# An image loop with two state buffers, the norm's W1 projection at the end of the step, and its pair differences opening the next step

## The chip, the cores and the metric

The kernel runs on 1 core of a Trainium2 chip. The metric is the device time of one execution in microseconds. Before the change it is 3559.36, the median of 3 runs (3549.56 to 3570.86). A core has TensorE (PE, matrix multiplies into PSUM), VectorE (DVE), ScalarE (ACT), GpSimd (POOL) and SyncE (SP, which issues transfers). Each works through its own program in order, and the programs meet only at semaphores: an instruction whose semaphore is not there yet holds everything behind it on its engine.

## What is computed

64 images of 64 channels by 256 steps go through an audio tower of three parts. All of the reference that matters here, shortened:

```python
def tok(enc_output, ...):                     # per image: 80 x 512 out
    x = relu(batchnorm(upsample2(enc)))       # 64 x 512
    for l in range(4):
        y1, y2 = split(conv1d(x, conv_ws[l]) + conv_bs[l])        # 5 taps
        c = soft_sign(cond_ws[l] @ repeat(enc, 2) + cond_bs[l])
        x = sigmoid(y1) * (y2 + c) + x
    return out_w @ x + out_b

def attn(x, ...):                             # per image: 80 tokens of 512
    xn = layernorm(x) * gamma + beta
    h = xn @ W1.T                             # 80 x 128
    pair = relu(h[:, None] - h[None] + b1)    # 80 x 80 x 128
    pair = relu(pair @ W2.T + b2)
    sim = pair @ W3.T + b3                    # 80 x 80, diagonal set to 0
    mask = top 8 of each row of sim
    qkv = xn @ Wqkv.T + bqkv
    return x + (softmax(q k' / sqrt(2) + mask) v) @ Wout.T + bout

h = tok(x); h = h + attn(layernorm(h)); h = h + ffn(layernorm(h))
```

The third part, a feed-forward stage with routed experts and a shared expert, follows the loop over images. The change does not touch it.

## The kernel before, in words

`tokens_and_attention` holds one program for each engine. Its unit is a step. Step b does three things side by side for three images: the token stage of image b (`tok`), the pair network of image b-1 (`prs`) and the attention of image b-2 (`att`). `schedule` (L173) runs two steps ahead of a loop, 31 rounds of two steps in it, and two behind. Nothing reorders the work: what stands in an engine's `step` function, in that order, is what the engine does.

*Token stage.* The state `xs` of an image is one buffer of 128 partitions by 516: the upper half is the state shifted by one column, so that a matmul over 128 rows takes two of the convolution's taps. A layer is two matmuls of 512 columns from `xs` (L296) and a third from `xc` (L301), which holds the fifth tap and, in its lower half, the condition. ACT takes the gate, a tanh (`gate`, L442). DVE multiplies and adds to the state (`conv_out`, L583 and L586). ACT copies the new state into the upper half of `xs` and into `xc` (`top_copy`, L448 and L450). Then the next layer can start. Behind layer 3, PE upsamples the next image (`upsample`, L286), as soon as `conv_out` has read Y, and multiplies by `tok_w` (L377). ACT writes h (L508). DVE takes the norm: `bn_stats`, POOL's power for the reciprocal deviation, then xn (L682). The upsampled next image goes into `xs` (`upsampled`, L430) behind that, and PE runs layer 0 of the next image at the end of the step (L387), with the four transposes of xn (`turn`, L316) between its second and third matmul. ACT copies the transposed xn with gamma and beta into xnT (L526).

*Conditions.* PE multiplies `cond_w` (`start`, L279) into C, ACT takes the absolute value (`absolute`, L409), DVE adds 1, takes two reciprocals of 256 columns (`recip`, L563 and L565) and multiplies (`soften`, L572); ACT spreads the result over two columns each into `xc` (`condition` and `spread`, L417), one instruction for each layer.

*Pair network.* A step opens on PE with W1 (L345) and the q, k, v projection (L349) of the image whose xnT was written at the end of the step before. ACT copies the first to hT (L471). DVE takes the differences of all pairs in 8 chunks of 800 columns (`diff`, L596), ACT makes them positive (`pair_relu`, L455), PE multiplies each chunk by W2 (`chunk`, L325), ACT makes that positive (`relu`, L462), and PE multiplies four chunks at a time by W3 (`third`, L338). ACT copies the similarities out as `sim_rows` (L520).

*Attention.* SP stores `sim_rows` to memory (L220) and gathers it back as 80 by 80 with four transfers (L225). POOL masks the diagonal (L261). DVE takes the eight largest and their places (L610, L613). SP stores the places and reads them back to all partitions (L214, L216). DVE makes the picks (L625), PE picks keys and values (L365), DVE forms the scores (L634 to L644), ACT their exponential (L498), DVE the sums, the weighted values and the quotient (L652 to L665), PE turns (L381) and projects (L390), and DVE writes h1 (L692), which SP stores (L231).

The change's lines are the `step` functions of PE, ACT and DVE, `layer` (L289), `upsampled` (L421), and the buffer `xs` (L92).

Of the kernel before, what the change touches and what calls it, by code (L numbers as in the profile page):

```python
# [13 lines left out]
LN_EPS = 1e-5  # L14
# [21 lines left out]
def tokens_and_attention(nc, t, later=()):  # L36
# [16 lines left out]
    with ExitStack() as ctx:  # L53
# [38 lines left out]
        xs = sb("xs", [128, PAD])  # L92
# [177 lines left out]
        def _(pe):  # L270
# [18 lines left out]
            def layer(l, b, e, between=None):  # L289
# [3 lines left out]
                if l == 0:  # L293
                    pe.wait_ge(xc_top, L * b + 1)
                for m in range(2):
                    pe.matmul(Y[:, 0:D], conv_w[:, l, m, :], xs[:, 2 * m:2 * m + D], start=(m == 0), stop=False)  # L296
# [7 lines left out]
            def step(n, o, tok, prs, att):  # L304
# [36 lines left out]

                if prs:
                    pe.wait_ge(xnT_done, p + 1)
                    for k in range(KD):
                        mm = pe.matmul(X[:, KD * S:KD * S + S], w1[:, k, :], xnT[:, k, :],  # L345
                                       start=(k == 0), stop=(k == KD - 1))
                    mm.then_inc(hT_psum, 1)
# [20 lines left out]
                chunk(4)  # L368
                conv_layer(3)
                chunk(5)  # L370
                chunk(6)
                if tok:
# [4 lines left out]
                    pe.matmul(C[0:S, 0:D], tok_w[:, :], xs[0:CC, 2:2 + D], start=True, stop=True).then_inc(tok_done, 1)  # L377
# [14 lines left out]
            def first(n, o):  # L392
                start(n, o)
                upsample(n, o)
                layer(0, 0, 0)
                pe.wait_ge(soft_done, 1)
                start(n, o + 1)
# [5 lines left out]
        def _(act):  # L403
# [17 lines left out]
            def upsampled(n, o, part):  # L421

                b, e = 2 * n + o, o % 2
                act.wait_ge(up_done, b + 1)
                y = Y[:, :].rearrange("p (s t) -> p t s", s=2)
                dst, q, sig = {"top": (xs[0:CC, 2:2 + D], slice(0, CC), x_top),
                               "bottom": (xs[CC:, 1:1 + D], slice(CC, 2 * CC), x_bot),
# [3 lines left out]
                               bias=up_shift[q, :], scale=up_scale[q, :]).then_inc(sig, 1)  # L431

            def step(n, o, tok, prs, att):
# [4 lines left out]

                def gate(l):
                    if tok:  # L440
                        act.wait_ge(conv_done, L * b + l + 1)
                        act.activation(th[CC:, :], Y[0:CC, 0:D], ACT.Tanh, bias=gate_b[:, l:l + 1],  # L442
                                       scale=0.5).then_inc(th_done, 1)

                def top_copy(l):
                    if tok:
                        act.wait_ge(x_bot, 5 * b + l + 2)
                        act.activation(xs[0:CC, 2:2 + D], xs[CC:, 1:1 + D], ACT.Copy).then_inc(x_top, 1)  # L448
                        if l + 1 < L:
                            act.activation(xc[0:CC, e, l + 1, 0:D - 2], xs[CC:, 3:1 + D], ACT.Copy).then_inc(xc_top, 1)  # L450
# [17 lines left out]
                gate(0)  # L468
                if prs:
                    act.wait_ge(hT_psum, p + 1)  # L470
                    act.activation(hT[:, :], X[:, KD * S:KD * S + S], ACT.Copy).then_inc(hT_done, 1)  # L471
# [5 lines left out]
                if tok:  # L477
                    absolute(n, o + 1)
                    condition(n, o, [L - 1])
                top_copy(0)  # L480
                pair_relu(0, 1)
                pair_relu(1, 2)
                gate(1)
                relu(0)
                pair_relu(2, 3)
                relu(1)
                pair_relu(3, 4)
                top_copy(1)
                relu(2)
                relu(3)  # L490
                pair_relu(4, 6)
                gate(2)
                top_copy(2)
                relu(4)
                pair_relu(6, 8)
                if att:
                    act.wait_ge(exp_in, a + 1)
                    act.activation(prob[:, :, :], score[:, :, :], ACT.Exp, scale=HD ** -0.5).then_inc(exp_done, 1)  # L498
                gate(3)
                relu(5)  # L500
                relu(6)
                top_copy(3)
                spread(0)
                if tok:
                    act.wait_ge(tok_done, b + 1)
# [3 lines left out]
                relu(7)  # L509
                if tok:  # L510
                    upsampled(n, o + 1, "top")
                    act.wait_ge(x_top, 5 * b + 5)
# [1072 lines left out]
```

## Time and profile before

| | |
|---|---|
| median of 3 runs | 3559.36 us (3549.56 to 3570.86) |
| the profiled execution's own time | 3542.47 us |
| its span, from the first to the last instruction | 3539.5 us |
| busy in the span: PE, DVE, ACT, POOL | 3148.7, 2219.8, 1985.3, 341.9 us |
| mean granted TensorE clock | 0.945 of full |

The span is what the views cover; the execution's own time is 3 us longer. Times in the views are microseconds from the span's start. A timeline row gives an instruction's start and duration, its engine and line, what it writes and reads, and in brackets the engine's idle time before it and what ended that. Matmuls are pipelined and a row can hold several (x4), so a row's duration on PE runs from its first start to its last end. The granted clock of TensorE is 1.00 at 2.4 GHz and 0.50 at 1.2 GHz, a value between them a stretch with both. The loop over images lies between about 20 and 2180 us, the feed-forward stage behind it.

### The profile page before, as it was taken

How to read it: one execution, taken by the hardware profiler on the slowest of the kernel's cores; microseconds unless marked ns; L12 is line 12 of the kernel's file. 1: busy time of each engine (PE TensorE's matmuls, PEld its weight loads, DVE VectorE, ACT ScalarE, POOL GpSimd, SP SyncE). 2: the span in 40 equal slices, each digit the busy share in tenths (PEclk: the TensorE clock that was granted, in tenths of full speed). 3: DMA queues.
4: the chain of work that ended last, by engine and by line, in shares of the span. 5: the costliest groups of instructions: out<-in, count | busy, mean ns of one | idle time of the engine just before them, and what ended most of it. 6: DMA issues, size and time to landing. Idle time of an engine off the chain costs nothing. (4 is left out here: it accounts for less than half of the span.)

```text
span 3539.5 us, 45425 instructions
## 1 busy us (share of the span) xinstructions
PE 3148.7 (89%) x13030; PEld 1764.5 (50%) x13031; DVE 2219.8 (63%) x3980; ACT 1985.3 (56%) x3227; POOL 341.9 (10%) x578
## 2 busy tenths in 40 slices
PE   5888888888888888888888886959999899999998
PEld 2333333333333333333333332955555578888886
DVE  4788777788788788888878875563332233344334
ACT  4888777788788888887888874203332211111111
POOL 0000000000000000000000000202222211112111
PEclk9999888999999999999999997559999999999999
DMA  4000000000000000000000001603433312113111
GB/s 131 21 20 17 23 15 23 17 20 23 20 18 23 20 20 20 23 20 17 23 20 17 23 20 45 210 10 127 133 128 107 111 65 104 60 60 109 68 60 48
DMA packets 105814, 180.55 MB, mean 51 GB/s; under 512 B 28954, under 2 KB 42603, under 8 KB 105260
## 3 DMA queue, kind: packets, MB, share of 16 engines
q1 hardware_dynamic: 92332, 135.96, 11.6%
q0 software_dynamic: 13440, 44.05, 3.8%
q8 instruction: 24, 0.39, 0.0%
q14 instruction: 18, 0.15, 0.0%
HBM read 112.17 MB, written 67.80 MB: 51 GB/s over the span
## 5 line engine op out<-in xcount | busy, mean ns | idle before, releaser
L296 PE MATMUL Y<-xs,conv_w 128*128 128x512 f32 x1028 | 537.8, 648 | 128.2 <-ACT xs L448 112.4
L325 PE MATMUL Z<-pair,w 128*64 128x400 f32 x2048 | 439.7, 529 | 91.3 <-ACT pair L455 91.3
L596 DVE TENSOR_TENSOR pair<-hT 128x800 f32<-128x800 f32 (+1 forms) x384 | 481.5, 1281 | 4.3 <-ACT hT L471 0.4
L455 ACT ACTIVATE pair<-pair,vectors 128x800 f32<-128x800 f32 (+1 forms) x384 | 445.9, 1177 | 1.9 <-DVE pair L596 0.4
L296 PEld LDWEIGHTS Y<-xs,conv_w 128*128 128x128 f32 x1028 | 183.8, 199 | 420.8 <-ACT xs L448 212.2
L1419 ACT ACTIVATE region<-ffn_GU 128x512 f32<-128x512 f32 x80 | 47.9, 599 | 534.9 <-PE ffn_GU L1367 485.6
L462 ACT ACTIVATE r<-Z,vectors 128x400 f32<-128x400 f32 x512 | 289.6, 590 | 43.1 <-PE Z L325 33.4
L325 PEld LDWEIGHTS Z<-pair,w 128*64 128x64 f32 x2048 | 113.9, 137 | 391.6 <-ACT pair L455 231.1
L1454 DVE TENSOR_TENSOR ffn_hid_lo<-region,ffn_hid_hi 128x512 fp32r<-128x512 f32 x80 | 55.4, 693 | 373.9 <-ACT ffn_hid_hi L1429 373.9
L301 PE MATMUL Y<-xc,conv_w 128*128 128x512 f32 x514 | 266.9, 601 | 0.0
L1188 PE MATMUL ffn_RGU<-region,ffn_x_T 128*128 x704 | 258.2, 489 | 1.5 <-ACT ffn_x_T L1212 1.5
L1365 PE MATMUL ffn_GU<-ffn_x_hi,ffn_w_hi 128*128 128x512 f32 x640 | 253.4, 396 | 1.4 <-DVE ffn_x_lo L1437 1.4
L1366 PE MATMUL ffn_GU<-ffn_x_lo,ffn_w_hi 128*128 128x512 f32 x640 | 253.7, 396 | 0.0
L1367 PE MATMUL ffn_GU<-ffn_x_hi,ffn_w_lo 128*128 128x512 f32 x640 | 253.4, 396 | 0.0
L583 DVE SCALAR_TENSOR_TENSOR gated<-th,Y 64x512 f32<-64x512 f32 x256 | 177.1, 692 | 105.8 <-ACT th L442 101.9
L448 ACT ACTIVATE xs<-xs 64x512 f32<-64x512 f32 x256 | 161.0, 629 | 141.9 <-DVE xs L586 138.8
L565 DVE RECIPROCAL cabs<-cabs 128x256 f32<-128x256 f32 x130 | 227.7, 1752 | 4.2
L692 DVE TENSOR_TENSOR h<-G,hx 80x512 f32<-80x512 f32 x64 | 44.0, 687 | 284.9 <-PE G L390 284.9
L442 ACT ACTIVATE th<-Y,gate_b 64x512 f32<-64x512 f32 x256 | 174.2, 680 | 59.1 <-PE Y L301 54.4
L264 POOL TENSOR_TENSOR rstd<-veps,minus_half 80x2 f32<-80x2 f32 x64 | 45.1, 704 | 1576.0 <-DVE veps L676 1576.0
L417 ACT ACTIVATE xc<-soft,vectors 64x512 f32<-64x512 f32 x259 | 186.1, 719 | 11.1 <-DVE soft L572 4.6
L1220 ACT ACTIVATE ffn_h_T<-ffn_RHP 96x256 f32<-96x256 f32 x88 | 33.4, 380 | 277.0 <-PE ffn_RHP L1177 277.0
(193 smaller groups left out, 5414.8 us busy)
## 6 DMA issues: line engine op xcount, KB each, us to landing
y_d<-ffn_y SPq DMA_DIRECT2D x88, 256.0 KB, 2.4
sim_d<-sim_rows SPq DMA_DIRECT2D x64, 200.0 KB, 1.9
idx_all<-idx_d SPq DMA_DIRECT2D x64, 200.0 KB, 2.5
h_d<-h SPq DMA_DIRECT2D x64, 160.0 KB, 2.0
ffn_h_in<-h_d SPq DMA_DIRECT2D x40, 256.0 KB, 2.8
xn_d<-ffn_xn SPq DMA_DIRECT2D x40, 256.0 KB, 2.1
region<-xn_d SPq DMA_DIRECT2D x10, 1024.0 KB, 9.4
region<-h_d SPq DMA_DIRECT2D x10, 1024.0 KB, 11.5
```

The lines of the kernel that those rows point to most:

```text
L296: pe.matmul(Y[:, 0:D], conv_w[:, l, m, :], xs[:, 2 * m:2 * m + D], start=(m == 0), stop=False)
L301: pe.matmul(Y[:, 0:D], conv_w[:, l, 2, :], xc[:, e, l, :], start=False, stop=True).then_inc(conv_done, 1)
L325: mm = pe.matmul(Z[c % 2][PG * m:PG * m + PG, 0:CW], w2[:, :], pair[:, c, :, HALF * m:HALF * m + HALF], start=True, stop=True)
L417: act.activation(xc[CC:, e, l, :].rearrange("p (t s) -> p t s", s=2), soft[q, l // 2, :].unsqueeze(2).to_broadcast([CC, T, 2]), ACT.Identi ...
L455: act.activation(pair[:, lo:hi, :, :], pair[:, lo:hi, :, :], ACT.Relu, bias=b1).then_inc(pair_done, hi - lo)
L462: act.activation(r2[:, c, :], Z[c % 2][:, 0:CW], ACT.Relu, bias=b2).then_inc(r2_done, 1)
L565: dve.reciprocal(cabs[:, q], cabs[:, q]).then_inc(recip_done, 1)
L596: dve.tensor_tensor(pair[:, lo:hi, :, :].rearrange("p c i j -> p (c i) j"), hT[:, CH * lo:CH * hi].unsqueeze(2).to_broadcast(shape), hT[:, ...
L1188: mm = pe.matmul(GU[q][:, 0:2 * I], xT[:, q, k, :], eg_w[:, k, bass.ds(e, 1), :].squeeze(1), start=(k == 0), stop=(k == KD - 1))
L1365: pe.matmul(out, a_hi, b_hi, start=first, stop=False)
L1366: pe.matmul(out, a_hi, b_lo, start=False, stop=False)
L1367: return pe.matmul(out, a_lo, b_hi, start=False, stop=final)
```

## The change

`xs` becomes two buffers, one for the images of even number and one for the odd. So the next image's upsampled state can be written while tok_w still reads the old one. The order of the work in a step changes on three engines:

- Layer 0 of image b+1, with the transposes of xn in it, runs on PE between chunks 6 and 7 of step b. Its gate, `conv_out` and copies are at the end of step b too, no longer at the start of step b+1.
- The W1 projection of image b follows chunk 7 in step b, and ACT copies hT at the end of step b. The pair differences open step b+1 on DVE, and their relus open it on ACT. The q, k, v projection stays in step b+1, behind chunk 1.
- The picks run behind layer 3 instead of ahead of chunk 4, and upsampling and tok_w ahead of chunks 5 and 6. The conditions' matmuls of image b+1 move from step b-1 to step b, behind chunk 0.
- On DVE, `conv_out` of each layer, the norm and the conditions stand at other places, as below. Differences 4 and 5 are still one instruction, but made positive by two.

The diff, cut to its core:

```diff
-        xs = sb("xs", [128, PAD])
+        xs = sb("xs", [128, 2, PAD])
...
+                conv_layer(1)
+                chunk(0)
+                if tok:
+                    at_least(pe, h_done, b)
+                    start(n, o + 1)
+                chunk(1)
                 if prs:
-                    pe.wait_ge(xnT_done, p + 1)
-                    for k in range(KD):
-                        mm = pe.matmul(X[:, KD * S:KD * S + S], w1[:, k, :], xnT[:, k, :],
...
-                conv_layer(1)
-                chunk(0)
-                chunk(1)
+                conv_layer(2)
                 chunk(2)
                 chunk(3)
-                conv_layer(2)
                 third(0)
+                chunk(4)
+                conv_layer(3)
...
+                chunk(5)
+                chunk(6)
+                if tok:
+                    layer(0, b + 1, 1 - e, turn)
                 chunk(7)
+                if tok:
+                    pe.wait_ge(xnT_done, b + 1)
+                    for k in range(KD):
+                        mm = pe.matmul(X[:, KD * S:KD * S + S], w1[:, k, :], xnT[:, k, :],
...
-                if tok:
-                    pe.wait_ge(h_done, b + 1)
-                    start(n, o + 2)
                 third(1)
-                if tok:
-                    layer(0, b + 1, 1 - e, turn)
```

ACT's new order of a step, from the added lines of the diff: `pair_relu` 0 and 1, `gate(1)`, `relu(0)`, `pair_relu` 2, `top_copy(1)`, `relu(1)`, `absolute`, `condition` of layer 2, `pair_relu` 3 and 4, `gate(2)`, `relu` 2 and 3, `top_copy(2)`, `condition` of layer 3, `pair_relu` 5, `relu(4)`, hx, `gate(3)`, `pair_relu` 6 and 7 in one, `top_copy(3)`, `upsampled` twice, h, `spread(0)`, `relu(5)`, the exponential, `relu(6)`, `spread(1)`, xnT, `gate(0)` of the next image, `relu(7)`, hT, aoT, `top_copy(0)` of the next image, sim_rows.

DVE's: differences 0 to 3, `conv_out(1)`, maxima and places, qkv, differences 4 and 5, cabs and a reciprocal, the picks, `conv_out(2)`, differences 6 and 7, the other reciprocal, soft, `conv_out(3)`, the scores, the fifth tap's copy, the norm's statistics, the exponentials' sum, xn and its coefficients, the weighted values to aon, `conv_out(0)` of the next image, h1.

How the order stands on ACT at the end of a step and the start of the next (sim_rows is the copy of the similarities, hT that of the W1 projection, th the gate), before:

```order
L516 ACTIVATE aoT<-G 64x80 [waits aoT_psum]
L33 REGISTER_ALU [waits w3_done]
L520 ACTIVATE sim_rows<-W,vectors 128x400 [waits sim_out]
L417 ACTIVATE xc<-soft,vectors 64x512 [waits soft_done] x2
L526 ACTIVATE xnT<-X,vectors 128x80 [waits xnT_psum]
L526 ACTIVATE xnT<-X,vectors 128x80 x3
L441 ISA
L442 ACTIVATE th<-Y,gate_b 64x512 [waits conv_done]
L471 ACTIVATE hT<-X 128x80 [waits hT_psum]
L473 ISA
L475 ACTIVATE hx<-h,hx_shift,hx_scale 80x512 [waits h1_done,coef_done]
L408 REGISTER_ALU
```

And after the change:

```order
L434 ACTIVATE th<-Y,gate_b 64x512 [waits conv_done]
L459 ACTIVATE r<-Z,vectors 128x400 [waits w3_done,z_done]
L521 ACTIVATE hT<-X 128x80 [waits hT_psum]
L524 ACTIVATE aoT<-G 64x80 [waits aoT_psum]
L438 ISA
L439 ACTIVATE xs<-xs 64x512 [waits x_bot]
L441 ACTIVATE xc<-xs 64x510
L33 REGISTER_ALU [waits w3_done]
L530 ACTIVATE sim_rows<-W,vectors 128x400 [waits sim_out]
L451 ISA
L452 ACTIVATE pair<-pair,vectors 128x800 [waits diff_done]
```

hT and the two copies of layer 0 have moved from behind sim_rows to ahead of it, and the next step opens with the relu of the pair differences.

On DVE between the end of a step and the maxima (gated and the xs behind it are `conv_out`, pair the differences, h from G and hx is h1), before:

```order
L583 SCALAR_TENSOR_TENSOR gated<-th,Y 64x512 [waits th_done]
L586 SCALAR_TENSOR_TENSOR xs<-gated,xs 64x512 [waits gated_done]
L33 REGISTER_ALU [waits hT_done]
L596 TENSOR_TENSOR pair<-hT 128x800 [waits z_done]
L596 TENSOR_TENSOR pair<-hT 128x800 x2
L609 MEMSET turn 1x1 [waits sim_done]
L610 MAX top<-sim 80x8
L612 MEMSET turn 1x1 [waits top_done]
L613 MAX_INDEX idx<-top,sim 80x8
L596 TENSOR_TENSOR pair<-hT 128x800
L617 TENSOR_TENSOR qkv<-G,bqkv 80x192 [waits qkv_psum]
```

And after the change:

```order
L698 TENSOR_TENSOR h<-G,hx 80x512 [waits h1_free,hx_done,wo_done]
L33 REGISTER_ALU [waits hT_done]
L598 TENSOR_TENSOR pair<-hT 128x800 [waits z_done]
L598 TENSOR_TENSOR pair<-hT 128x800 x3
L580 REGISTER_ALU
L581 SCALAR_TENSOR_TENSOR gated<-th,Y 64x512 [waits th_done]
L584 SCALAR_TENSOR_TENSOR xs<-gated,xs 64x512 [waits gated_done]
L613 MEMSET turn 1x1 [waits sim_done]
L614 MAX top<-sim 80x8
L616 MEMSET turn 1x1 [waits top_done]
L617 MAX_INDEX idx<-top,sim 80x8
L620 TENSOR_TENSOR qkv<-G,bqkv 80x192 [waits qkv_psum]
```

Layer 0's `conv_out` now stands ahead of h1 (not shown), and layer 1's, which stood behind the maxima, ahead of them, behind four differences.

On PE behind layer 3 (Y from xc is the third matmul of layer 3, Z the chunks, G from pick the picks, Y from enc the upsampling, C from xs tok_w), before:

```order
L301 MATMUL Y<-xc,conv_w 128x512 [waits crep_done,xc_top]
L322 REGISTER_ALU
L325 MATMUL Z<-pair,w 64x400 [waits r2_done,pair_done]
L325 MATMUL Z<-pair,w 64x400
L322 REGISTER_ALU
L325 MATMUL Z<-pair,w 64x400 [waits r2_done,pair_done]
L325 MATMUL Z<-pair,w 64x400
L286 MATMUL Y<-enc,up_w 128x256 [waits gated_done]
L286 MATMUL Y<-enc,up_w 128x256
L375 REGISTER_ALU
L376 REGISTER_ALU [waits x_top]
L377 MATMUL C<-xs,tok_w 80x512 [waits soft_done]
```

And after the change:

```order
L299 MATMUL Y<-xc,conv_w 128x512 [waits crep_done,xc_top]
L363 MATMUL G<-qkv,pick 80x128 [waits qkv_done,pick_done]
L363 MATMUL G<-qkv,pick 80x128 x7
L286 MATMUL Y<-enc,up_w 128x256 [waits gated_done]
L286 MATMUL Y<-enc,up_w 128x256
L369 REGISTER_ALU
L370 REGISTER_ALU [waits x_top]
L371 MATMUL C<-xs,tok_w 80x512 [waits soft_done]
L320 REGISTER_ALU
L323 MATMUL Z<-pair,w 64x400 [waits r2_done,pair_done]
L323 MATMUL Z<-pair,w 64x400
L320 REGISTER_ALU
```

The two chunks between layer 3 and the upsampling have moved behind tok_w, and the picks have come to their place.

## Rows read from the trace of the kernel before

**Rows 1.** Stretches (busy us by engine, granted clock, DMA); starts of h (L508): all, three steps, five steps.

```profile
954.00:986.00 32.00, 27.61 (x121) 12.02 (x120) 26.16 (x45) 26.80 (x42) 1.64 (x2) 1.00 0.07 21
...
927.00:930.00 3.00, 3.00 (x8) 0.78 (x9) 2.85 (x10) 1.46 (x3) 0.00 (x0) 0.62 0.00 0
...
L508 ACT ACTIVATE h<-C,vectors x64: 682/683/684, 55.9 to 2143.8; 80x512 f32<-80x512 f32 x64
...
L508 ACT ACTIVATE h<-C,vectors x4: 682/683/683, 1027.6 to 1124.5; 80x512 f32<-80x512 f32 x4
...
L508 ACT ACTIVATE h<-C,vectors x6: 682/682/683, 420.0 to 599.8; 80x512 f32<-80x512 f32 x6
```

**Rows 2.** Timeline, PE of one step: start us, us, engine, line, out<-in, [idle <-releaser].

```profile
1006.25 1.98 PE L296 MATMUL Y<-xs,conv_w 128*128 128x512 f32 x4 [1.62 <-ACT xs L448]
...
1025.01 1.13 PE L286 MATMUL Y<-enc,up_w 64*128 64x256 f32 x4 [0.68 <-DVE gated L583]
...
1026.47 1.08 PE L377 MATMUL C<-xs,tok_w 64*80 64x512 f32 x2 [0.33 <-ACT xs L448]
```

**Rows 3.** Timeline of the same step, ACT, DVE and PE from h to the similarity's rows.

```profile
1000.27 0.44 PE L316 MATMUL X<-ident,xn 80*128 80x80 f32 x4
...
1000.75 1.34 ACT L526 ACTIVATE xnT<-X,vectors 128x80 f32<-128x80 f32 x4
...
1002.12 0.68 ACT L442 ACTIVATE th<-Y,gate_b 64x512 f32<-64x512 f32 x1
...
1005.57 0.63 ACT L448 ACTIVATE xs<-xs 64x512 f32<-64x512 f32 x1
...
1006.74 1.81 ACT L455 ACTIVATE pair<-pair,vectors 128x800 f32<-128x800 f32 x2
...
1009.84 0.69 DVE L583 SCALAR_TENSOR_TENSOR gated<-th,Y 64x512 f32<-64x512 f32 x1 [0.43 <-ACT th L442]
...
1023.11 0.42 ACT L498 ACTIVATE prob<-score 80x256 f32<-80x256 f32 x1 [0.76 <-DVE score L644]
...
1025.71 0.59 DVE L652 TENSOR_REDUCE psum_<-prob 80x32 f32<-80x256 f32 x1
...
1026.37 0.72 ACT L417 ACTIVATE xc<-soft,vectors 64x512 f32<-64x512 f32 x1
...
1028.42 0.59 ACT L462 ACTIVATE r<-Z,vectors 128x400 f32<-128x400 f32 x1
...
1030.32 0.54 DVE L682 TENSOR_SCALAR xn<-h,mv,rstd 80x512 f32<-80x512 f32 x1 [0.19 <-POOL rstd L264]
```

**Rows 4.** The similarity's trip: page, store's landing; timeline, gathers (SP) and mask (POOL).

```profile
sim_d<-sim_rows SPq DMA_DIRECT2D x64, 200.0 KB, 1.9
...
1001.08 2.60 SPq L225 DMA_DIRECT2D sim_in<-sim_d  x4
...
1005.16 0.71 POOL L261 TENSOR_TENSOR sim<-sim_in,off_diag 80x80 f32<-80x80 f32 x1 [7.14 <-DMA sim_in<-sim_d]
```

**Rows 5.** Timeline, DVE from the maxima to differences 6 and 7.

```profile
1007.56 0.23 DVE L610 MAX8 top<-sim 80x8 f32<-80x80 f32 x1
...
1009.06 0.35 DVE L617 TENSOR_TENSOR qkv<-G,bqkv 80x192 f32<-80x192 f32 x1
...
1011.29 1.83 DVE L596 TENSOR_TENSOR pair<-hT 128x1600 f32<-128x1600 f32 x1
...
1015.78 1.81 DVE L596 TENSOR_TENSOR pair<-hT 128x1600 f32<-128x1600 f32 x1
```

**Rows 6.** Timeline, ACT's rest of the path, and the picks on PE.

```profile
1003.51 0.81 ACT L475 ACTIVATE hx<-h,hx_shift,hx_scale 80x512 f32<-80x512 f32 x1
...
1017.27 1.98 PE L365 MATMUL G<-qkv,pick 80*80 80x128 f32 x16
...
1020.73 1.62 ACT L455 ACTIVATE pair<-pair,vectors 128x1600 f32<-128x1600 f32 x1
...
1028.91 1.56 ACT L430 ACTIVATE xs<-Y,up_shift,up_scale 64x512 f32<-64x512 f32 x2
```

More of the change, by code:

```diff
@@ L431, in upsampled, with gate, top_copy @@
                                bias=up_shift[q, :], scale=up_scale[q, :]).then_inc(sig, 1)
+            def gate(l, b):
+                act.wait_ge(conv_done, L * b + l + 1)
+                act.activation(th[CC:, :], Y[0:CC, 0:D], ACT.Tanh, bias=gate_b[:, l:l + 1],
+                               scale=0.5).then_inc(th_done, 1)
+            def top_copy(l, b, e):
+                act.wait_ge(x_bot, 5 * b + l + 2)
+                act.activation(xs[0:CC, e, 2:2 + D], xs[CC:, e, 1:1 + D], ACT.Copy).then_inc(x_top, 1)
+                if l + 1 < L:
+                    act.activation(xc[0:CC, e, l + 1, 0:D - 2], xs[CC:, e, 3:1 + D], ACT.Copy).then_inc(xc_top, 1)
             def step(n, o, tok, prs, att):
@@ L466, in spread @@
                         condition(n, o + 1, [l])
[L468 to L471, printed above, removed]
+                pair_relu(0, 1)
+                pair_relu(1, 2)
+                if tok:
+                    gate(1, b)
+                relu(0)
+                pair_relu(2, 3)
+                if tok:
+                    top_copy(1, b, e)
+                relu(1)
+                if tok:
+                    absolute(n, o + 1)
+                    condition(n, o, [L - 2])
+                pair_relu(3, 4)
+                pair_relu(4, 5)
+                if tok:
+                    gate(2, b)
+                relu(2)
+                relu(3)
+                if tok:
+                    top_copy(2, b, e)
+                    condition(n, o, [L - 1])
+                pair_relu(5, 6)
+                relu(4)
                 if prs:
@@ L477, in step @@
                 if tok:
[L478 to L494, printed above, removed]
-                pair_relu(6, 8)
[L496 to L503, printed above, removed]
+                    gate(3, b)
+                pair_relu(6, 8)
                 if tok:
+                    top_copy(3, b, e)
+                    upsampled(n, o + 1, "top")
+                    upsampled(n, o + 1, "bottom")
                     act.wait_ge(tok_done, b + 1)
@@ L508, in step @@
                     act.activation(h[:, :], C[0:S, 0:D], ACT.Identity, bias=tok_b).then_inc(h_done, 1)
[L509 to L512, printed above, removed]
[L513 to L520 removed]
+                spread(0)
+                relu(5)
+                if att:
+                    act.wait_ge(exp_in, a + 1)
+                    act.activation(prob[:, :, :], score[:, :, :], ACT.Exp, scale=HD ** -0.5).then_inc(exp_done, 1)
+                relu(6)
                 spread(1)
[L522 removed]
                 if tok:
@@ L528, in step @@
                     ins.then_inc(xnT_done, 1)
+                    gate(0, b + 1)
+                relu(7)
+                if tok:
+                    act.wait_ge(hT_psum, b + 1)
+                    act.activation(hT[:, :], X[:, KD * S:KD * S + S], ACT.Copy).then_inc(hT_done, 1)
+                if att:
+                    act.wait_ge(aoT_psum, a + 1)
+                    act.activation(aoT[0:KQ, :], G[0:KQ, 1, 0:S], ACT.Copy).then_inc(aoT_done, 1)
+                if tok:
+                    top_copy(0, b + 1, 1 - e)
+                if prs:
+                    act.wait_ge(w3_done, 2 * p + 2)
+                    at_least(act, sim_out, 16 * p)
+                    act.activation(sim_rows[:, :], W[:, 0:CW], ACT.Identity, bias=b3).then_inc(sim_rows_done, 1)
             def first(n, o):
                 absolute(n, o)
-                condition(n, o, range(L - 1))
+                condition(n, o, range(L - 2))
                 for part in ("top", "bottom", "fifth"):
                     upsampled(n, o, part)
+                gate(0, 0)
+                top_copy(0, 0, 0)
             schedule(act, step, first)
@@ L606, in step @@
                 diff(2, 3)
+                diff(3, 4)
+                if tok:
+                    conv_out(1, b, e)
                 if att:
@@ L618, in step @@
                                       ALU.add).then_inc(qkv_done, 1)
-                conv_out(1)
                 diff(4, 6)
@@ L696, in first @@
                 soften(n, o)
+                conv_out(0, 0, 0)
                 dve.wait_ge(att_w_in, 16 * 6)
```

109 lines of the change are left out of this document (42 added, 67 removed).

## The prediction

> **What bounds the kernel now.** I read first the busy time by stretches and the starts of h, the copy that ends each image's token stage (L508). Between 954 and 986 us, TensorE at its full 2.4 GHz, PE is busy 27.61 of 32 us, ACT 26.80 and DVE 26.16 [rows 1]: three engines near the same load, none full. h starts 64 times from 55.9 to 2143.8 us; where the clock stays up, three steps take 96.9 us, 32.29 each [rows 1]. So 63 steps at 32.29 make 2034 of the 2088 us between the first and the last h, and **54 us is the bill for the clock**: stretches at 1.2 GHz, such as the one that begins in 927 to 930 (granted 0.62 there), and a run of images from 420 to 600 us that need 35.95 each [rows 1]. The reader is to see that the image loop makes 60% of the time and that its step is a chain through all engines, not one engine's work.
>
> Then the waits of one step. PE stands 1.62 us ahead of layer 1 of the convolution, for the copy of the state into its upper half (ACT L448), then 0.68 ahead of the upsampling and 0.33 ahead of tok_w [rows 2]. The first is where this change works: hT (behind projection W1), hx, cabs and a condition stand on ACT between gate 0 and that copy. Another wait costs nothing today, the similarity's trip through memory. sim_rows' store lands after 1.9 us, the four gathers start then, and POOL's mask starts 4.08 after the first gather's issue and takes 0.71: 6.69 us from sim_rows to the masked sim [rows 4]. POOL ends at 1005.87 and DVE takes the maxima at 1007.56 [rows 4, 5]: **1.69 us to spare**.
>
> **The change, part by part.**
>
> *Two state buffers, layer 0 and W1 in the step before.* No instruction is added on PE or DVE; what moves on PE (W1's matmuls, layer 0, the conditions' matmuls) keeps its length. No DMA is added or moved: after sim_rows SP still has store, gathers, h1's store and the next image's load in this order. So all of the gain must come from waits.
>
> *The wait removed.* Layer 0's gate and copies and hT now stand ahead of sim_rows, and layer 1 opens the step with its state ready: the 1.62 goes. It can't all be kept, since something else closes the loop next.
>
> *The wait that takes its place.* DVE's way to the maxima gets shorter. After the change it has there h1 (a pass over 80x512, taken as long as h's 0.68 [rows 1]), four differences (half of 1.83 each [rows 5], 3.66) and conv_out of layer 1 (1.45, from L583's start at 1009.84 to the next instruction's at 1011.29 [rows 3, 5]): 5.8 together. I put h1's start 0.7 before the end of sim_rows, which stands behind two copies on ACT, while h1 does not. So DVE arrives 5.1 after sim_rows, and the masked sim needs 6.7: **DVE will stand some 1.6 us at the maxima**, and behind it in its queue are qkv, differences 4 to 7, both reciprocals, pick and conv_out of layers 2 and 3. They carry the rest of the step, so the trip comes to lie on the loop's path. I sum this path from h to the next h:
>
> - h 0.68 [rows 1]; condition 0.72, relu 0.59, exponential 0.42, the sum over it 0.59, xn 0.54, turn until xnT starts 0.48 (1000.27 to 1000.75), xnT 1.34, gate 0.68, conv_out 1.45, two copies 1.17 (1005.57 to 1006.74), sim_rows, taken as a relu of the same shape, 0.59 [rows 3]: 9.25.
> - The trip: 6.69 [rows 4].
> - Maxima and index 0.23 each, 0.5 with the hand-off; qkv 0.35; differences 4 and 5, cabs, reciprocal, pick 4.49 (1011.29 to 1015.78, the same order before and after) [rows 5]; conv_out 1.45: 6.79.
> - Copies 1.17, condition 0.72, one pair relu 0.91 (half of 1.81), relu 0.59, gate 0.68 [rows 3]; hx 0.81, a double pair relu 1.62, the two upsampled halves 1.56 [rows 6]; one copy 0.63 [rows 3]: 8.69.
>
> Together 31.42. Neighbours on one engine overlap by up to 0.1 or stand a little apart (two copies of 0.63 would leave ACT at 1006.83, the next starts at 1006.74), and a pass to another engine costs 0.05 (L448's end at 1006.20, PE's start at 1006.25 [rows 2, 3]); over some thirty joints I allow 0.2 more, with 0.3 to either side. **31.6 us a step, 0.69 less than 32.29**, and 0.69 × 64 = 44 us. Ends: 31.3 to 31.9, 63 to 25 us.
>
> *The split pair relu.* Differences 4 and 5 are made positive by two instructions: 1.81 for two of 800 columns against 1.62 for one of 1600 [rows 3, 6], 0.2 more on ACT. The half on the path is in the sum; the other lies in ACT's time ahead of it.
>
> *The rest* (conditions' matmuls and cabs later, hx later, soft earlier, qkv after chunk 1) is hidden by DVE's wait at the maxima, and would cost at most its own duration, 0.35 to 0.81, if that were gone.
>
> *The clock.* It falls where PE has waited 0.68 and 0.33, around upsampling and tok_w [rows 1, 2]. After the change the picks (1.98 [rows 6]) stand between layer 3 and the upsampling, which must wait for gate and the first half of conv_out, 0.68 + 0.69 [rows 3]. So the first wait can go; I let half of it go, as gate may start late, which leaves 0.67 of the 1.01, and two thirds of the bill, 36 us, 18 saved. But third(0) now has only chunks 2 and 3 ahead of it, and will stand about 2 us for relu 3; no row prices what the clock makes of that. Bounds: bill gone (54 saved), or paid in every step (35.95 − 32.29 = 3.66, × 64 = 234, 180 lost). I take 18, since the place of the fall is the row that I have.
>
> Sum: 44 + 18 = 62 less than the profiled execution's 3542.5 (span 3539.5, and 3 around it). The median of the timed runs, 3559.4, lies 17 above it; the gain is taken off the median: **3497**.
>
> *A rule weighed against the row.* The row gives 6.69 us for the trip. The Trainium skill, DMA: Bandwidth & Descriptors, Rules for kernel authors, says that a transfer issued early and waited for late hides its fixed cost, which its section on the anatomy of a DMA puts near 2.0 us. This change does the reverse, moving the wait toward the issue. By the page's figure the trip would take an estimated 2 × 2.0 + 0.7 = 4.7 us, DVE would not wait at the maxima, and the first rival's time would follow; by the row it waits. The row is kept.
>
> **Rivals.**
>
> *The trip stays hidden* (0.10). If DVE does not wait at the maxima, ACT is next: 26.8 of own work, 0.2 for the split relu, and about 3 us of waits that the new order leaves it (for the first difference, for conv_out's state, for the turned xn): 30.0. 2.3 × 64 = 147, and 18 from the clock: 3394. For it: most of the 4.08 is issue of four small gathers. Against: the same four stand there in every step.
>
> *No change* (0.20). The trip, which goes into the step one to one, grows by 0.7, since h1's store and the next load now issue while DVE already waits for the last gather; or ACT's fuller order passes the delay on. Then 32.3 a step: 3559. The Trainium skill, Perfetto Trace Analysis, Identifying the Most-Contended Engine, says to relieve the engine of highest occupancy first; by that rule the time would stay, since the change takes nothing off any engine and adds 0.2 to ACT. Against: PE's wait of 1.62 is in the rows and its cause is moved.
>
> *Slower* (0.14). The clock falls at the new wait of third(0), step after step, as from 420 to 600 us. It decides from a bill of 116 (54 paid now, 44 gained, 18 of measurement), 32 of the 64 steps at 3.66. At 45 steps the bill is 165: 3559 − 44 + 165 − 54 = 3626. For it: the trace shows falls that repeat for five steps. Against: beside most of today's waits of 1.62 the clock holds.
>
> *The change does not do what it says.* If hT came late (its W1 stands behind layer 0, chunk 7 and xnT), the differences would not open the step. By the order hT needs only to end before h1 leaves DVE, which waits for wout behind third(1). A late hT would eat the gain up to its lateness and end near no change; its chance is in that case.
>
> **How the numbers follow.** The forecast, 31.6 a step with the bill reduced, has 0.56: 3497, alone 3460 to 3535 (the sum's ends, the bill from gone to as before). A measurement of this kernel tells about 0.5%, 18 us, from no change. Faster by more: the forecast but for 0.01 on its slow side, and the hidden trip: 0.65. Same: that 0.01, and no change but for 0.02: 0.19. Slower: 0.16. The range, 3442 to 3576, leaves out most of the hidden trip and the falling clock and takes in no change with its own 0.5%.
>
> **What would show it.** Right: three steps between h's near 94.8 us; POOL's masked sim about 6.7 after sim_rows, and DVE idle 1.5 to 2 us ahead of the maxima, released by POOL; PE's 1.62 ahead of layer 1 gone, a wait near 2 us ahead of third(0), for relu 3. Wrong: maxima without a wait and a step near 30; a trip over 7 us; or more stretches at 1.2 GHz than now, which would take the gain whatever the order does.

## The result and the profile after

The changed kernel takes 3460.07 us (median of 4 runs, 3452.91 to 3462.42), the kernel before, run beside it, 3554.46: a ratio of 0.9735, interval 0.9704 to 0.9766. The profiled execution took 3459.0 us against 3542.5 before, 83.5 less. Ratios, here and below, leave out executions more than 1.5% above the fastest of their kernel (one of two_buffers at 3583.36 us, two of after_direct, one of layer0_next_filled at 6504.94, for which nothing on record shows a cause).

First the starts of h (now L503): all 64, then four of them around three steps in which the clock stays up.

```profile
L503 ACT ACTIVATE h<-C,vectors x64: 682/682/684, 56.8 to 2058.4; 80x512 f32<-80x512 f32 x64
...
L503 ACT ACTIVATE h<-C,vectors x4: 682/682/683, 471.2 to 565.6; 80x512 f32<-80x512 f32 x4
```

Then the stretches, with the columns of [rows 1]: the whole loop from the first h to the last, the same three steps, and the next step, in which the clock falls.

```profile
56.80:2058.40 2001.60, 1801.88 (x7585) 784.57 (x7587) 1639.26 (x2811) 1718.39 (x2701) 64.92 (x125) 0.98 0.07 21
...
471.20:565.60 94.40, 84.52 (x365) 36.88 (x363) 78.51 (x136) 81.86 (x129) 3.11 (x6) 1.00 0.07 21
565.60:598.00 32.40, 29.59 (x125) 12.83 (x123) 26.17 (x46) 27.42 (x44) 1.03 (x2) 0.96 0.07 21
```

The loop went from 2087.9 us to 2001.6, 86.3 less; the rest of the program took 3 us more. Three steps take 94.4, **31.47 each instead of 32.29** [rows 1]: 0.82 × 63 = 52 us. 63 steps of 31.47 make 1983, so the bill of the clock is 2002 − 1983 = **19 us instead of 54**: 35 us. Together 87, which is the gain. A step with a fall now costs 32.40 − 31.47 = 0.93, where it was 3.66 in the run of images from 420 to 600 us [rows 1]; 19 us are some twenty such steps.

Now the waits of a step, in the timeline from one h at 1010.55 to the next at 1041.86; rows 2 to 6 hold the same places of before.

```profile
1010.55 0.68 ACT L503 ACTIVATE h<-C,vectors 80x512 f32<-80x512 f32 x1
...
1019.03 1.88 PE L294 MATMUL Y<-xs,conv_w 128*128 128x512 f32 x4
1019.23 0.69 DVE L698 TENSOR_TENSOR h<-G,hx 80x512 f32<-80x512 f32 x1 [1.17 <-PE G L389]
1019.26 0.59 ACT L530 ACTIVATE sim_rows<-W,vectors 128x400 f32<-128x400 f32 x1
1019.84 3.68 DVE L598 TENSOR_TENSOR pair<-hT 128x800 f32<-128x800 f32 x4
...
1021.79 2.60 SPq L225 DMA_DIRECT2D sim_in<-sim_d  x4
...
1025.76 0.35 POOL L261 TENSOR_TENSOR sim<-sim_in,off_diag 80x80 f32<-80x80 f32 x1 [12.58 <-DMA sim_in<-sim_d]
...
1026.16 0.06 DVE L613 MEMSET turn<- 1x1 f32 x1 [1.19 <-POOL sim L261]
...
1031.80 0.88 PE L336 MATMUL W<-r,w 128*32 128x400 f32 x8 [1.06 <-ACT r L459]
...
1032.43 0.69 DVE L584 SCALAR_TENSOR_TENSOR xs<-gated,xs 64x512 f32<-64x512 f32 x1
...
1038.70 1.13 PE L286 MATMUL Y<-enc,up_w 64*128 64x256 f32 x4 [0.27 <-DVE gated L581]
...
1040.36 1.08 PE L371 MATMUL C<-xs,tok_w 64*80 64x512 f32 x2 [0.53 <-ACT xs L439]
...
1041.86 0.68 ACT L503 ACTIVATE h<-C,vectors 80x512 f32<-80x512 f32 x1
```

The reader is to see three things. PE's layer 1 (L294 at 1019.03) has no wait where it had 1.62 [rows 2]. DVE stands 1.19 ahead of the memset that opens the maxima, and POOL's mask releases it. And the path runs as the prediction laid it: h to the end of sim_rows at 1019.85, 9.30; the trip to POOL's end at 1026.11, 6.26; maxima to the end of layer 2's sum (L584) at 1033.12, 7.01; copies to the next h, 8.74; together 31.31, a step a little shorter than the 31.47. Over the loop the two new waits stand as follows in the waits view (waiter, releaser: us in total, times, longest), 300 to 1900 us:

```profile
DVE turn L613 <- POOL sim L261: 66.9, 50, 1.5
PE W L336 <- ACT r L459: 61.6, 51, 1.4
```

That is 1.34 us a step at the maxima and 1.21 ahead of third(0).

### The profile page after: what moved, and what is told of

It is laid out like the page before. It is cut to its first block and busy times, and to the rows that moved or that the text cites. A ratio compares the mean times of both kernels' runs of the same rounds, so it can differ in the third digit from the quotient of the medians.

```text
span 3456.4 us, 45450 instructions
## 1 busy us (share of the span) xinstructions
PE 3131.5 (91%) x13026; PEld 1752.6 (51%) x13027; DVE 2206.7 (64%) x3982; ACT 2021.1 (58%) x3293; POOL 316.6 (9%) x578
## 5 line engine op out<-in xcount | busy, mean ns | idle before, releaser
L294 PE MATMUL Y<-xs,conv_w 128*128 128x512 f32 x1028 | 514.2, 624 | 41.8 <-ACT xs L439 32.7
L452 ACT ACTIVATE pair<-pair,vectors 128x800 f32<-128x800 f32 (+1 forms) x448 | 468.8, 1056 | 79.4 <-DVE pair L598 71.6
L598 DVE TENSOR_TENSOR pair<-hT 128x800 f32<-128x800 f32 (+1 forms) x384 | 468.4, 1259 | 2.0
L323 PE MATMUL Z<-pair,w 128*64 128x400 f32 x2048 | 454.3, 546 | 13.9 <-ACT pair L452 13.9
L294 PEld LDWEIGHTS Y<-xs,conv_w 128*128 128x128 f32 x1028 | 189.9, 198 | 304.7 <-issue 185.5
L336 PE MATMUL W<-r,w 128*32 128x400 f32 x1024 | 112.5, 511 | 79.4 <-ACT r L459 79.4
L584 DVE SCALAR_TENSOR_TENSOR xs<-gated,xs 64x512 f32<-64x512 f32 x257 | 177.5, 691 | 8.7
```

The costliest lines, as they stand in the source:

```text
L294: pe.matmul(Y[:, 0:D], conv_w[:, l, m, :], xs[:, e, 2 * m:2 * m + D], start=(m == 0), stop=False)
L323: mm = pe.matmul(Z[c % 2][PG * m:PG * m + PG, 0:CW], w2[:, :], pair[:, c, :, HALF * m:HALF * m + HALF], start=True, stop=True)
L452: act.activation(pair[:, lo:hi, :, :], pair[:, lo:hi, :, :], ACT.Relu, bias=b1).then_inc(pair_done, hi - lo)
L598: dve.tensor_tensor(pair[:, lo:hi, :, :].rearrange("p c i j -> p (c i) j"), hT[:, CH * lo:CH * hi].unsqueeze(2).to_broadcast(shape), hT[:, ...
```

## The experiments

A stretch row below runs, where nothing else is said, from a kernel's first h to its last, 63 steps; its third figure from the end is the granted clock.

### One part of the change at a time

**two_buffers**: the kernel before, with the second state buffer alone.

```diff
-        xs = sb("xs", [128, PAD])
+        xs = sb("xs", [128, 2, PAD])
-                    pe.matmul(Y[:, 0:D], conv_w[:, l, m, :], xs[:, 2 * m:2 * m + D], start=(m == 0), stop=False)
+                    pe.matmul(Y[:, 0:D], conv_w[:, l, m, :], xs[:, e, 2 * m:2 * m + D], start=(m == 0), stop=False)
...
```

> The kernel before with two state buffers and nothing else: the order of every engine stays. Theory (the gain is waits that the new order removes): a step of 32.3 us as before, and the time within 0.5% of 3554. Rival (the second buffer itself frees a wait, the upsampled image's write behind tok_w): steps shorter by up to 0.4, 25 us faster.

3547.05 us, ratio 0.9967 (0.9927 to 1.0007): no change. The buffer only permits the moves.

**w1_next_step**: the changed kernel with W1's matmuls and the copy hT back at the start of the next step.

```diff
+                if prs:
+                    pe.wait_ge(xnT_done, p + 1)
+                    for k in range(KD):
+                        mm = pe.matmul(X[:, KD * S:KD * S + S], w1[:, k, :], xnT[:, k, :],
+                                       start=(k == 0), stop=(k == KD - 1))
+                    mm.then_inc(hT_psum, 1)
                 conv_layer(1)
                 chunk(0)
...
-                if tok:
-                    pe.wait_ge(xnT_done, b + 1)
...
```

> The changed kernel with W1's matmuls and the copy hT back at the start of the next step. Theory (the loop is closed by the similarity's trip, and DVE stands at the maxima for 1.2 us behind h1 and four differences): hT may come up to 1.2 us later and be taken out of that wait, so the step stays within 0.2 of 31.5 and the time within 0.5% of 3460. Rival (the early W1 is what pays): the differences start later by W1, its copy and the hand-offs, 1.0 + 0.24, and the step grows by 0.7 to 1.2, 3505 to 3537.

Its h starts, and its row of the waits view, 300 to 1900 us:

```profile
L506 ACT ACTIVATE h<-C,vectors x64: 683/683/685, 55.9 to 2049.2; 80x512 f32<-80x512 f32 x64
```

```profile
DVE turn L613 <- POOL sim L261: 30.7, 50, 0.8
```

3449.09 us, ratio 0.9712 (0.9649 to 0.9775), a loop of 1993.3 against 2001.6: no slower than the change, so the early W1, and the earlier start of the differences that comes with it, bring nothing. The second row says why: DVE reaches the maxima later and waits 0.61 a step instead of 1.34, but it still waits, and the trip still sets when it goes on.

**layer0_next_step**: the changed kernel with layer 0's gate, sum and copies back in the next step.

```diff
+                if tok:
+                    gate(0, b)
+                    top_copy(0, b, e)
                 pair_relu(0, 1)
...
-                    gate(0, b + 1)
...
-                    top_copy(0, b + 1, 1 - e)
...
+                    conv_out(0, b, e)
...
-                    conv_out(0, b + 1, 1 - e)
```

> The changed kernel with the gate, conv_out and copies of layer 0 back at the start of the next step (its matmuls stay at the end of the step before). Theory (layer 1 with its state ready is what removes the 1.62 us ahead of it): the differences wait for conv_out, layer 1 for gate, conv_out and copy, 2.0 us or more on PE, and the step goes back to 32.3 to 32.8, the time to 3515 to 3560. Rival (what pays is W1 and the relus of the pair differences ahead of the step): within 0.3 of 31.5 a step, 3460 to 3480.

```profile
55.90:2312.90 2257.00, 1911.56 (x7585) 819.61 (x7587) 1643.87 (x2811) 1709.38 (x2701) 70.49 (x125) 0.93 0.06 18
```

3715.25 us, ratio 1.0457 (1.0389 to 1.0525), 155 us over the expected range: 2257.0 / 63 = 35.83 a step, at a mean granted clock of 0.93. The expectation had a longer step and no more falls. How much of it is the step and how much the clock, layer0_next_filled tells below.

**chunks_back**: the changed kernel with chunks 5 and 6 ahead of the upsampling again.

```diff
+                chunk(5)
+                chunk(6)
                 if tok:
                     pe.wait_ge(gated_done, L * b + L)
                     upsample(n, o + 1)
...
-                chunk(5)
-                chunk(6)
```

> The changed kernel with chunks 5 and 6 back ahead of the upsampling on PE, behind the picks; layer 0 then follows tok_w at once. Theory (upsampling and tok_w are next to the path, as the copy of layer 3 and the upsampled halves stand ahead of h on ACT): 1.56 us more ahead of the upsampling against 0.27 of wait there, so h is later by 1.0 to 1.3 and the step 32.3 to 32.8. The clock's bill, some 20 us with the change, should stay small if what pays there is that full matmuls follow tok_w closely (layer 0 does), and go back toward 54 if chunks 5 and 6 behind tok_w are what pays. Time 3510 to 3560. Rival (PE has the slack for it): 31.5, 3460.

Its loop, and PE's timeline from the picks to the upsampling:

```profile
56.70:2116.90 2060.20, 1783.38 (x7589) 776.30 (x7589) 1643.96 (x2811) 1717.20 (x2703) 65.04 (x125) 0.99 0.06 20
```

```profile
1030.15 1.91 PE L363 MATMUL G<-qkv,pick 80*80 80x128 f32 x16
1031.99 0.89 PE L323 MATMUL Z<-pair,w 128*64 128x400 f32 x4
1033.26 0.89 PE L323 MATMUL Z<-pair,w 128*64 128x400 f32 x4 [0.38 <-ACT pair L452]
1034.09 1.13 PE L286 MATMUL Y<-enc,up_w 64*128 64x256 f32 x4
```

3517.52 us, ratio 0.9915 (0.989 to 0.9941), 57 us slower than the change. 2060.2 / 63 is 32.70 a step, 1.23 more than 31.47. The clock still falls now and then (granted 0.99 over the loop), but no step after the first is shorter than 32.62 or longer than 33.01, so next to nothing of a bill is left: +77 for the step, −19 for the clock, 58 by the loop. So the bill stays small with only layer 0 behind tok_w, and chunks 5 and 6 behind it are not needed for that. The timeline shows the two chunks, with a wait for ACT between them, standing between the picks and the upsampling, on which tok_w and h hang. The picks stand there too, as they did not in the kernel before: 1.23 us is the price of both in that place, not what the kernel before paid for the chunks alone.

### The trip

**before_longer_trip** and **after_longer_trip**: one more multiply on POOL ahead of the mask.

```diff
+                    wide = off_diag[:, :].unsqueeze(1).to_broadcast([S, 2, S])
+                    pool.tensor_tensor(spare[:, :, :], wide, wide, ALU.mult)
                     pool.tensor_tensor(sim[:, :], sim_in[:, :], off_diag[:, :], ALU.mult).then_inc(sim_done, 1)
```

> The kernel before with the longer trip (one more multiply on POOL, 80x160, ahead of the mask, 0.35 to 1.5 us while DVE works). Theory (1.7 us to spare): the step stays at 32.3, the time within 0.5% of 3554. Rival: plus 0.35 to 1.5 a step, 3577 to 3650.

> The changed kernel with one more multiply on POOL, of 80x160 into a buffer that nothing reads, between the gathers' landing and the mask: the similarity's trip grows by its 0.35 to 0.75 us and nothing else. Theory (the trip is on the loop's path, one to one): the step grows by the same 0.35 to 0.75 and DVE's wait at the maxima too, 3482 to 3508. Rivals (ACT or PE sets the step, DVE's wait there is slack): the wait grows, the step stays at 31.5, 3460.

**before_direct** and **after_direct**: the store to memory is left out, and the four gathers read sim_rows itself.

```diff
-                    sp.dma_start(sim_d, sim_rows[:, :]).then_inc(sim_out, 16)
-                    sp.wait_ge(sim_out, 16 * p + 16)
...
-                                         sim_d.rearrange("(g r) (i j) -> r g i j", g=4, i=CH)[2 * s + m]
-                                         ).then_inc(sim_back, 16)
+                                         sim_rows[2 * s + m:128:32, :]).then_inc(sim_back, 16)
```

> The kernel before with the same shorter trip. Theory (there the trip has 1.7 us to spare and is on no path): POOL masks 1.9 us earlier, the step stays at 32.3 and the time within 0.5% of 3554. Rival (the trip costs the kernel before as well): a step shorter by up to 1.9, down to 3435.

> The changed kernel with the store of the similarities left out: the four gathers read the rows straight from on-chip memory, so the trip is shorter by the store's 1.9 us, if the gathers take what they took. Theory (the trip is on the path until ACT's own work and waits close the loop at 30.0 to 30.5): a step of 30.0 to 30.5, no wait of DVE at the maxima or one under 0.3, the time 3365 to 3400. Rival (the trip is not on the path): 31.5 a step, 3460. Rival (gathers between partitions are slower than from memory by as much as the store took): 31.5 too, but with POOL's start as late as now.

Two steps of after_longer_trip at full clock, and POOL's added multiply in its timeline:

```profile
L506 ACT ACTIVATE h<-C,vectors x3: 682/682/682, 1506.1 to 1569.6; 80x512 f32<-80x512 f32 x3
```

```profile
1039.28 0.45 POOL L263 TENSOR_TENSOR spare<-off_diag 80x160 f32<-80x160 f32 x1 [13.47 <-DMA sim_in<-sim_d]
```

Five steps of after_direct at full clock, then its last 54:

```profile
149.90:303.40 153.50, 140.65 (x609) 61.64 (x607) 130.92 (x226) 136.05 (x216) 5.20 (x10) 1.00 0.05 15
334.50:2085.50 1751.00, 1639.73 (x6536) 704.14 (x6538) 1411.86 (x2430) 1474.93 (x2323) 56.10 (x108) 0.92 0.05 14
```

In the kernel before, the trip is free both ways: 3561.98 us (ratio 1.0032, 0.9997 to 1.0066) with the longer one and 3539.23 (0.9985, 0.9948 to 1.0021) with the shorter; the median distance of two h's is 32.31 in both and 32.30 in the kernel before. In the changed kernel it is not: 0.45 more on POOL makes the step 63.5 / 2 = 31.75, 0.28 more, and the time 3485.77 us (ratio 0.9814, 0.975 to 0.9878), 26 over the change, of which 0.28 × 63 = 18 are the step. So the 1.69 to spare of [rows 4, 5] are gone, as the step sum had it. But the step grew by less than the expected 0.35 to 0.75: the trip holds it, and not one to one.

The shorter trip missed its expectation of 3365 to 3400: its four executions lie far apart, at 3419.82, 3462.13, 3474.29 and 3485.31 us (median 3468.21; ratio 0.9709, 0.9615 to 0.9802, from the first two). Whether it is faster than the change at all is not clear. The mean granted clock is lower in all four (0.921 to 0.947) than in the change (0.951 to 0.953). The rows, of the longest execution, tell two things apart. The five steps at full clock take 153.5 / 5 = 30.70, 0.77 less, so the trip does hold the step. The last 54 take 1751 / 54 = 32.43 at a granted clock of 0.92: in this execution the clock took back more than the step gave.

### The clock

If idle stretches of TensorE bring the falls, work that nobody needs should stop them. Three matmuls of 128 rows and 256 columns were added to a step, one ahead of tok_w and two ahead of third(0), into banks that the next matmul overwrites; layer0_next_filled has four more ahead of layer 1.

```diff
+                        pe.matmul(W[:, 0:T], conv_w[:, 0, 0, :], conv_w[:, 0, 0:2, :], start=True, stop=True)
+                        pe.matmul(W[:, 0:T], conv_w[:, 0, 0, :], conv_w[:, 0, 0:2, :], start=True, stop=True)
+                    pe.wait_ge(r2_done, NCH * p + 4 * s + 4)
...
                     upsample(n, o + 1)
+                    pe.wait_ge(soft_done, b + 2)
+                    pe.matmul(C[:, 0:T], conv_w[:, 0, 0, :], conv_w[:, 0, 0:2, :], start=True, stop=True)
                     pe.wait_ge(x_top, 5 * b + 5)
-                    pe.wait_ge(soft_done, b + 2)
```

> The kernel before with three 128-row, 256-column matmuls a step that compute nothing that is kept: one between the upsampling and tok_w, two ahead of third(0); TensorE waits at both places anyway. Theory (the step of 32.29 and the bill of the clock, 54 us in the profile of before, are two separate things, and TensorE's waits round the 64-row matmuls of the upsampling and tok_w bring the bill): undisturbed steps stay 32.3, steps of 34.7 and more all but vanish, 3500 us (3490 to 3515). Rival 1 (the long steps come from something else than idle stretches of TensorE): 3540 to 3570. Rival 2 (the added matmuls hold up tok_w or third(0)): undisturbed steps over 32.5, 3515 or more.

> The changed kernel with the same three added matmuls a step. Theory: the step of 31.47 stays, the bill of 20 us goes: 3440 us (3432 to 3450), and the distance to the kernel before with the same matmuls is that of the undisturbed steps alone, 0.82 x 64 = 52 us, not the 94 of the two kernels without them. Rival 1 (the steps of 32.4 are not the clock's): 3455 to 3465. Rival 2 (the added matmuls hold up tok_w): over 3465.

> The shorter trip of the similarity (no store, four gathers straight from sim_rows) in the changed kernel, with the same three added matmuls. Without them its undisturbed steps took 30.68 and nearly all others 32.0 to 32.85 at a fallen clock, and nothing was gained. Theory (the trip does hold the step of the changed kernel, and the clock took the gain back): steps of 30.7, 3460 - 20 - 0.79 x 64 = 3390 us (3380 to 3405). Rival (the clock falls where the shorter step leaves TensorE idle in another place, which these three do not fill): 3420 to 3480 as before.

> The changed kernel with layer 0's gate, sum and copies in the next step, and added matmuls: the same three, and four ahead of layer 1, where TensorE waits for layer 0's state. Without them every step took 35.3 or 36.4 with the clock down in each, 3715 us. Theory (TensorE's wait ahead of layer 1 is back, 1.62 us as in the kernel before, and sets the step; the rest of the 255 us is the clock): undisturbed steps of about 33.1, 3440 + 1.62 x 64 = 3544 us (3525 to 3565). Rival (the step itself is 35 to 36 us long for reasons of its own order, whatever the clock): 3690 or more.

The loops of before_filled, after_filled, direct_filled and layer0_next_filled:

```profile
56.60:2115.90 2059.30, 1843.91 (x7969) 842.86 (x7971) 1663.83 (x2816) 1691.99 (x2642) 97.21 (x125) 1.00 0.06 20
```

```profile
57.10:2034.20 1977.10, 1875.21 (x7963) 834.56 (x7965) 1639.35 (x2811) 1716.73 (x2701) 64.96 (x125) 1.00 0.07 21
```

```profile
56.90:1992.30 1935.40, 1867.08 (x7963) 834.48 (x7965) 1639.28 (x2811) 1713.73 (x2702) 65.28 (x125) 1.00 0.05 15
```

```profile
53.60:2168.90 2115.30, 1976.11 (x8467) 928.89 (x8469) 1644.65 (x2811) 1711.83 (x2701) 70.56 (x125) 1.00 0.06 20
```

The trip in the timeline of direct_filled (ACT, SP, POOL, DVE), and the start of a step in that of layer0_next_filled (DVE, PE):

```profile
1018.47 0.59 ACT L530 ACTIVATE sim_rows<-W,vectors 128x400 f32<-128x400 f32 x1
...
1019.09 2.27 SPq L223 DMA_DIRECT2D sim_in<-sim_rows  x4
1022.61 0.35 POOL L258 TENSOR_TENSOR sim<-sim_in,off_diag 80x80 f32<-80x80 f32 x1 [10.24 <-DMA sim_in<-sim_rows]
1024.22 0.06 DVE L613 MEMSET turn<- 1x1 f32 x1
```

```profile
1001.22 0.69 DVE L705 TENSOR_TENSOR h<-G,hx 80x512 f32<-80x512 f32 x1 [3.04 <-PE G L398]
...
1004.07 1.98 PE L294 MATMUL Y<-xs,conv_w 128*128 128x512 f32 x4 [1.16 <-ACT xs L448]
```

The granted clock of all four is 1.00, so these loops are taken as steps without falls.

| kernel | time, us | ratio to before | step, us |
|---|---|---|---|
| before_filled | 3508.35 | 0.9893 (0.9869 to 0.9917) | 2059.3 / 63 = 32.69 |
| after_filled | 3433.61 | 0.9682 (0.9658 to 0.9705) | 1977.1 / 63 = 31.38 |
| direct_filled | 3387.60 | 0.9556 (0.9532 to 0.9579) | 1935.4 / 63 = 30.72 |
| layer0_next_filled | 3568.65 | 1.0054 (1.003 to 1.0079) | 2115.3 / 63 = 33.58 |

- after_filled: the step stayed and the bill went, 26 us of time. That TensorE's waits at these places bring the falls is shown; which of the two places matters more was not separated.
- before_filled: the theory's time, but half of its second rival came in too. The bill of 54 went, and the step grew by 0.40, 25 us, so the added matmuls do hold something up there. Without these 25, the two filled kernels lie 75 − 25 = 50 us apart by their times and 82 − 25 = 57 by their loops, near the 52 of the steps.
- direct_filled: 72 us below the change and **the fastest of all**. Its trip takes 3.90 (1019.06 to 1022.96), the maxima no longer wait on it, and the same edit whose gain was unclear in after_direct now brings 46 us, beside after_filled. What holds the step at 30.72 was not tried; the wait that is new on DVE, right behind the maxima, is for the q, k, v projection (27.8 us in 52 steps between 300 and 1900 us, 0.53 a step).
- layer0_next_filled: 3.65 us above its range. The step is 33.58, 2.20 more than after_filled, where 1.62 were put; the clock's part of layer0_next_step is 2257.0 − 2115.3 = 142 us. The rows show the place: the sum of layer 0 stands behind h1 again, for which DVE waits 3.04 us, and layer 1 waits for that sum. The four matmuls ahead of layer 1 are over by then, as PE still waits 1.16 us.

## Why the prediction was right, and where it missed

- **The wait removed, the wait in its place.** As predicted: PE's 1.62 is gone, DVE stands 1.34 us at the maxima (forecast 1.6), POOL releases it, and the pair of longer trips shows that this wait holds the step.
- **The sum of the path.** 31.6 predicted, 31.47 measured. Three of its four terms lie within 0.22 (9.30, 7.01 and 8.74 for 9.25, 6.79 and 8.69). The trip was mis-sized: 6.26 for 6.69, mostly because the mask took 0.35 and not the 0.71 of [rows 4]. The misses have both signs, so the total is closer than the trip: luck in part. The gain of the step is 52 us for 44.
- **The clock, the term that missed.** The step "two thirds of the bill, 36 us, 18 saved" measured 19 left and 35 saved. It took the bill as proportional to the waits around the upsampling; these fell from 1.01 to 0.80, less than forecast, and yet the bill fell by more. A fall became cheap (0.93 a step). Why is not shown: chunks_back speaks against a need for chunks 5 and 6 behind tok_w, and layer 0, which follows tok_w in both, was not moved by itself.
- **The level.** The gain was taken off the median, 3559.4. Beside the change the kernel before ran at 3554.5, and the profiled executions lie 83.5 apart: 62 forecast, 8 more from the step, 17 from the clock, 3 lost outside the loop. The forecast of 3497 was 37 too slow; the 3460 of the result is the very edge of the 3460 to 3535 given for the forecast's own mechanism.
- **Which move pays.** The prediction credited the whole of the change to waits and singled out W1's early place as what lets the differences open the step. The runs say otherwise: W1 brings nothing. The prediction held that a late hT would eat the gain up to its lateness; w1_next_step has it late and loses nothing, since DVE's wait at the maxima, which the prediction itself put at 1.6 us, takes the lateness in. Layer 0's state ahead of h1 is worth 2.20 a step and chunks 5 and 6 behind tok_w 1.23, as long as the picks stand ahead of the upsampling, a move that the prediction did not price. Both are priced inside the new order; all moves together gave only 0.82 over the kernel before, so the parts lean on each other and don't add up.
- **third(0)** waits 1.21, not some 2 us.
- **Rivals.** A hidden trip was put at a step of 30.0; direct_filled, where the trip is hidden, has 30.72. No change would have needed a trip grown by 0.7; it shrank by 0.43. The falling clock did not come in the change, but it is no invention: layer0_next_step and after_direct have it in step after step.
- **The Trainium skill's price of the trip.** The row was right to be kept. One transfer less took 6.26 − 3.90 = 2.36 us off the trip: the gathers issue 0.03 behind sim_rows instead of 1.94, 1.91 less, and from their issue to the mask it is 3.52 instead of 3.97. By the Trainium skill, DMA: Bandwidth & Descriptors, Anatomy of one DMA, a transfer that GpSimd issues has a fixed cost near 2.0 us; these are issued by SyncE, and their 1.91 is close to it. The rows also show what the estimate of 4.7 left out: four gathers issue one behind the other, 2.27 to 2.60 us in all.
- **The rule of the fullest engine.** From the change to after_filled no engine was relieved: PE's busy time rose by 73 us (1801.9 to 1875.2), DVE's and ACT's stayed within 2 (1639 and 1718), and the time fell by 26. By the Trainium skill, Perfetto Trace Analysis, Identifying the Most-Contended Engine, the engine of highest occupancy is to be optimized first. Read as taking work off it, as the prediction's rival read it, the runs don't bear that out, since waits and the clock set the time here; the wait of 1.62 that the change removed did stand on PE, the fullest engine of the loop.

## What to carry to other kernels

When a wait is moved off a loop, sum the path through the wait that was hidden before: its slack (1.69 us here) against what the move takes from it gives the new step. Price moves one by one where the code allows it, since the one that names a change may be the one that brings nothing. And where a step gets shorter but the time does not, look at the granted clock before giving the edit up: a few matmuls in waits turned an edit that lay between 40 us faster and 25 us slower than the change into one that is 72 us faster.

## What was not expected of the hardware

A shorter step can lock itself into falls of the clock: after_direct, in its profiled execution, gained 0.77 us a step and then paid 1.73 on average over 54 on end (32.43 against 30.70). With three useless matmuls a step, in waits, the same program takes 3387.6 us, where its executions without them took 3419.8 to 3485.3. By the Trainium skill, TensorE: Matmul & The Clock Gate, A second HAM failure mode, frequent short idling between groups of matmuls makes the clock fall and come back over and over; these runs agree.

POOL's mask, 80x80, has no fixed price. Its row before (min, median and max in ns) and after:

```profile
L261 POOL TENSOR_TENSOR sim<-sim_in,off_diag x51: 348/806/1195, 325.5 to 1984.4; 80x80 f32<-80x80 f32 x51
```

```profile
L261 POOL TENSOR_TENSOR sim<-sim_in,off_diag x50: 348/350/352, 327.3 to 1883.3; 80x80 f32<-80x80 f32 x50
```

Before, it ran in most steps beside DVE's pair differences; the one of [rows 4] lies from 1005.16 to 1005.87 across the joint of the first and the second of them. After, DVE stands still and waits for it. By the Trainium skill, GPSIMD Engine Reference, Specifications, POOL shares its way to SBUF with DVE and contends with instructions of two SBUF inputs, which the differences are; the rows agree, with 0.81 against 0.35 us. They look as if the mask waits for the difference under way: in layer0_next_filled it starts at 1006.82, the fourth difference ends at 1007.09 and the mask at 1007.30; in direct_filled these are 1022.61, 1022.72 and 1022.96. It ends some 0.2 us behind the difference both times, and so takes 0.48 and 0.35. So the 0.71 that the prediction carried over from [rows 4] was too much for a step in which DVE stands still.
